# Loading 25 instead of 32 tap rows per channel group in the sampling stage of a deformable-convolution layer

**Profile.** How to read it: one execution, slowest core, us unless ns; L and a number is a source line. 1 busy time by engine, 2 the same in 40 slices (tenths; PEclk the granted TensorE clock), 3 DMA queues, 4 the chain that set the end, 5 groups by cost and what they waited for, 6 DMA issues and landing times. The chain is left out here.

```text
span 4889.3 us, 96481 instructions
## 1 busy us (share of the span) xinstructions
PE 3834.9 (78%) x33202; PEld 3201.9 (65%) x33202; DVE 2765.0 (57%) x5709; ACT 2152.3 (44%) x3576; POOL 1306.8 (27%) x1237
## 2 busy tenths in 40 slices
PE   7898889897446767666677669999999999996233
PEld 5666666665234555554666669999999999996222
DVE  1799999999623333333566655555555555553222
ACT  2355555554312222221222256666666666664222
POOL 0255554555501111111455500000000000002565
PEclk7999999998668777887555589999999999997555
DMA  3455555553267888886444444443443443434777
GB/s 108 133 162 161 168 169 165 166 163 121 69 183 216 223 220 222 223 222 192 133 138 140 140 149 142 139 156 135 141 154 134 150 146 135 158 136 129 246 246 244
DMA packets 526225, 803.75 MB, mean 164 GB/s; under 512 B 48282, under 2 KB 377852, under 8 KB 520820
## 3 DMA queue, kind: packets, MB, share of 16 engines
q1 hardware_dynamic: 418244, 497.19, 33.3%
q0 software_dynamic: 54000, 171.49, 10.7%
q10 hardware_dynamic: 53696, 131.29, 8.8%
HBM read 502.35 MB, written 297.47 MB: 164 GB/s over the span
## 5 line engine op out<-in xcount | busy, mean ns | idle before, releaser
L1545 DVE TENSOR_TENSOR h_split<-HM,h_split 128x512 fp32r<-128x512 f32 x568 | 386.8, 691 | 481.9 <-ACT h_split L1510 481.9
L1448 PE MATMUL psY<-w_split,h_split 128*128 128x256 f32 x2272 | 633.7, 279 | 0.0
L1449 PE MATMUL psY<-w_split,h_split 128*128 128x256 f32 x2272 | 627.7, 276 | 0.0
L1450 PE MATMUL psY<-w_split,h_split 128*128 128x256 f32 x2272 | 627.5, 276 | 0.0
L1528 ACT ACTIVATE HM<-psH,b_sb 128x512 f32<-128x512 f32 x568 | 390.6, 688 | 534.5 <-PE psH L1450 534.5
L442 DVE SCALAR_TENSOR_TENSOR psF<-XL,dw_sb,psF 128x512 f32<-128x512 f32 x768 | 547.3, 747 | 15.2 <-PE psF L404 14.0
L1435 POOL DMA_DIRECT2D ye<-Y x71 | 54.1, 762 | 1565.2 <-DVE Y L1572 1520.4
L1448 PE MATMUL psH<-x_split,w_split 128*128 128x512 f32 x1136 | 442.0, 389 | 8.1 <-DVE w_split L1545 8.1
L1450 PE MATMUL psH<-x_split,w_split 128*128 128x512 f32 x1136 | 448.1, 394 | 0.0
L1449 PE MATMUL psH<-x_split,w_split 128*128 128x512 f32 x1136 | 446.1, 393 | 0.0
L798 PE MATMUL psD<-A,V 120*32 120x48 f32 (+1 forms) x11264 | 202.1, 230 | 301.5 <-DMA V<-v_pad 189.0
(11 more groups left out here) (177 smaller groups left out, 7888.8 us busy)
## 6 DMA issues: line engine op xcount, KB each, us to landing
w_sb<-in_w SPq DMA_DIRECT2D x142, 1024.0 KB, 8.1
V<-v_pad SPq DMA_DIRECT2D x704, 120.0 KB
taps_t<-KB SPq DMA_DIRECT2D x64, 768.0 KB, 3.7
KT<-taps_t ACTq DMA_DIRECT2D x144, 288.0 KB, 6.9
xe<-zero ACTq DMA_DIRECT2D x40, 1024.0 KB
p_XR<-xe SPq DMA_DIRECT2D x71, 512.0 KB, 4.6
ye<-Y POOLq DMA_DIRECT2D x71, 512.0 KB, 4.4
X<-in_x SPq DMA_DIRECT2D x64, 512.0 KB, 5.1
```

What stands on the lines that cost most here:

```text
L1448: nc.tensor.matmul(out, a[0], b[0], start=start, stop=False)
L1449: nc.tensor.matmul(out, a[0], b[1], start=False, stop=False)
L1450: return nc.tensor.matmul(out, a[1], b[0], start=False, stop=stop)
L1545: return nc.vector.tensor_tensor(part, whole, high, ALU.subtract)
```

**Starting point.**

| what | value |
|---|---|
| median of 3 runs | 4902.97 us |
| profiled execution, its own time | 4890.89 us |
| its span | 4889.3 us |
| PE, DVE, ACT, POOL busy in the span | 78%, 57%, 44%, 27% |
| stage `deform`, first load to last store (timeline) | about 1366 to 2312 us |
| PE busy in that stage (windows) | 624.7 of 946 us |
| loads of `KT` in that stage | 192, in 144 of them 288 KB and in 48 of them 160 KB |
| loads of `V` in that stage | 704, 120 KB each |

**Reference program.**

```python
acc = corner(y0, x0, wy0 * wx0) + corner(y0, x1, wy0 * wx1) \
    + corner(y1, x0, wy1 * wx0) + corner(y1, x1, wy1 * wx1)     # bilinear, per group and tap
out = jnp.einsum('nglpc,nglp->nglc', acc.reshape(n, G, Lo, P, gc), m)
out = out.reshape(n, L, c) @ op_w.T + op_b
x = x + out
```

**Change tried.** Each load of `KT` brings the first 25 rows of a group's 32 and writes 25 partitions. The seven others of each part are cleared once, when the stage begins, by one memset of the whole of `KT` (96 partitions, two buffers), and the first loads wait for it.

```diff
-        w_in, sel_done = sem("w_in"), sem("sel_done")
+        w_in, sel_done, clear = sem("w_in"), sem("sel_done"), sem("clear")
...
+            nc.gpsimd.memset(KT[:], 0.0).then_inc(clear, 1)
             with pool.Fori(0, B) as n:
...
                 for r in range(PARTS):
-                    act.dma_start(KT[TAPP * r:TAPP * (r + 1), u % 2].rearrange("p g y w -> p g (y w)")[:, :, :size],
-                                  parts[n, r, h, :, :, c0:c0 + size]).then_inc(kt_in[u % 2], 16)
-
+                    act.dma_start(KT[TAPP * r:TAPP * r + TAPS, u % 2].rearrange("p g y w -> p g (y w)")[:, :, :size],
+                                  parts[n, r, h, :TAPS, :, c0:c0 + size]).then_inc(kt_in[u % 2], 16)
+
+            act.wait_ge(clear, 1)
             load_taps(0, 0)
             load_taps(0, 1)
```

**Effect.** New time over old: 1.0074, so slower.

| | median of the runs | runs |
|---|---|---|
| before | 4898.64 us | 4893.71 to 4904.24, 4 runs |
| after | 4930.0 us | 4925.83 to 4940.15, 4 runs |

The ratio is 1.0074, with a 95% interval of 1.0047 to 1.0101: slower by 36 us of 4898.64 by the ratio (the two medians are 31 us apart), where 275 were forecast. The profiled execution after the change took 4940.15 us and its span is 4938.6 us.

A forecast was written before the change was run, and what follows sets the result against it. Transfers on the DMA engines were taken to bound the sampling stage: the sum on five engines rises from 99 to 134 against a ceiling near 109, 217 to 334 us more, taken as 275, giving 5178 us, range 5080 to 5290 us.

The forecast's parts named there:

- 25 rows go over five engines: Taps' loads in the sampling stage: 25 rows divide over five engines at most, 32 over sixteen; 217 to 334 us more.
- The step that failed: Sampling stage: taps' share on each of five engines scaled from 23% to 58%, the sum from 99 to 134.
- a ceiling of 109: Most an engine can show, from value loads alone at 68.4% of sixteen engines, on ten engines; packets overlap by 1.09.
- some microseconds: The memset of the taps' buffer: claimed to add some microseconds, once.
- an even dealing: Rival for the taps' loads: 25 rows over all sixteen engines, up to 45 us back, 4860 us; over 0.2% faster: 0.06.

**Why the prediction had the cause right and the size wrong.**

**The cause: 25 rows go over five engines.** The prediction read from the value loads, which reach 68.4% of sixteen engines alone and no more, that a load is dealt out by its outer count, and that 25 rows would lie on five engines. That held, and it is the main cause of the measured loss. The same 25 rows, bytes and clearing, with the load cut into 24 rows and one, took 0.9976 of the time before (0.9963 to 0.9989), where the change took 1.0074 (1.0047 to 1.0101): 1.0% of the kernel, 48 us, hangs on how the rows are dealt: over five engines, five rows of a group on each, or over twelve with two rows each and three for the last row. Loads of 26 rows gave 0.9977. The 25 rows cut by groups, twice the loads on the same five engines, kept most of the loss (1.0043). A load of 31 rows, dealt to one engine, showed 6.6% of sixteen engines, and the kernel took 6540 us. The Trainium skill, "DMA: Bandwidth & Descriptors", section on why a DMA increments its semaphore by 16, says that the largest number up to 16 that divides the slowest dimension of both sides is the number of engines; the traces agree for 31 rows (one) and for the value loads (ten).

**How it reaches the end.** The values' ten engines also carry taps. After the change five of those carry more, and the values' part on them comes last; no trace names the engines, so this is read from rates. In a stretch with almost only value loads the kernel after moves 112 GB/s at a share of 30.9%, about half of the 219 GB/s and 68.0% of the kernel before. Between 1420 and 2290 us the values' queue held a share of 55% or more in 256 us before the change and in 50 us after; with the 25 rows cut into 24 and one it was 202 us again. An estimate of why the rate falls even where values run alone: issuing one load of 120 KB takes SyncE's queue 786 ns, so engines without a backlog get values at 156 GB/s in all, under the 223 of ten engines with work queued. TensorE waited 286.3 us for values, against 189.0 before and 150.9 with the rows cut into 24 and one.

**The step that failed: a packet's recorded time was taken for work of its engine.** The prediction scaled the taps' share of 23% by 25/32 and 16/5 to 58% on each of the five, 134 with the values and the residual, against 99 before and a ceiling of 109 (100 and a little overlap of packets), and got 217 to 334 us. The taps measured 12.0% of sixteen engines, 38% on each of the five, and the sum 106. With 106 in place of 134 the prediction's own working gives between nothing, as it is under the ceiling, and 946 x 106/99 - 946 = 67 us; the stage measured 40 us more. A packet of the taps took 127 ns on sixteen engines, 126 on fourteen, 118 on thirteen, 100 on nine, 94 on five and 89 on one (how many engines is read from the rows of a load, by the rule above; packets of 2304 bytes alone took 163, 164, 153, 124, 111 and 100 ns in the same order, so the mix of sizes isn't the reason). On sixteen with nothing beside them they moved 224 GB/s, 14 an engine, at a share of 95.7%; one engine alone moved 25. Much of the recorded time on sixteen engines was therefore not work of the engine itself but, as I read it, waiting on something that the engines share, and it went away when fewer took part. The values' packets, too, went from 55 to 50 ns.

**What the sum should have been.** An estimate by bytes, with the price at saturation from the kernel whose loads of 31 rows went to one engine. That engine carried 8.65 MB of values (704 loads of 120 KB on ten engines), 4.2 MB of the residual (176 transfers, 67 MB, on sixteen) and 48.8 MB of taps, 61.6 MB in a stage of 2612 us: 23.6 MB a millisecond. At that rate the busiest engine of the kernel before, with 16.0 MB, needs 678 us of its 960, 71%, not the 91% that the prediction's 99 of 109 gave it. After the change it has 20.7 MB and needs 877 us. Even that fits under the stage's 960, so by this estimate the busiest engine never set the time of the whole stage, and there was no reason for the stage to grow in proportion to its load. (Beside others an engine may do less than 23.6, so both times are the least that it needs.) What showed is 1000.6 us, 40 more in the profiled executions. That these 40 us are the part which the two buffers of values could not hide is not shown, as no run changed the buffers. The estimate also doesn't rank the other kernels: with 27 rows on nine engines the busiest one has 17.6 MB, more than before, and that kernel was the fastest. The Trainium skill, "Perfetto Trace Analysis", section on identifying the most-contended engine, says to use HBM utilization for the DMA engines instead of occupancy, since with sixteen of them occupancy misleads. The traces agree that it misleads: a share of 95.7% hid engines at 14 GB/s, where one alone moved 25.

**The other terms.** The memset and the wait for it cost 0.2% (1.0003 to 1.0037) when they were the only change, with loads of 32 rows; the prediction's "some microseconds" is within that. From there the 25 rows as 24 and one, with 25/32 of the taps' bytes, took off 0.4% (1.002 to 0.9976, 22 us), half of the 45 us that the prediction gave to an even dealing (its own sum, 5 of 99 of 946 us, is 48). So the loss splits into about 10 us for the clearing, 22 us off for the bytes, and 48 us on for the five engines, 36 in all; the first has an interval of 1 to 18 us, and the second holds the step from sixteen engines to twelve too.

**What stays open.** What the sixteen engines wait on with these loads isn't shown by any trace. Values alone on ten engines stop at 223 GB/s and taps alone on sixteen at 224, so that both loads end at one rate; with the residual beside them a stretch of 2 us in the kernel before (1566 to 1568 us) moved 356 GB/s, so it is no limit on all transfers together. Cutting the rows into loads of 16 and 9, or 16 and 11, took 1.007 and 1.0086 of the time before, with value packets of 58 to 61 ns, though no engine had more than two rows of a group; twice as many loads are not the reason, since the 25 rows cut by groups into twice the loads took 1.0043. Why that cut costs wasn't found, so rows that lie on more engines are not enough by themselves to be faster.

**What to carry to other kernels.**

Before a load is trimmed, see which engine counts divide its rows, and then measure, as two ways of dealing 25 rows over more engines came out 1% apart: 26 rows, 27, or 24 and one were faster than 32, and 25 in one load were slower, with the fewest bytes of all. To price a shift of load between DMA engines, begin with the bytes of each engine against the rate of one that is known to be saturated, and not with the recorded time of packets that run beside fifteen others; it gives the size of a step, not the order of close variants. When five of the values' ten engines got more taps, TensorE's waits for values went from 189.0 to 286.3 us, though the value loads themselves hadn't changed; so count the other queues' traffic on a load's engines too.

**What was not expected of the hardware.**

A load of 27 rows on nine engines took 0.9934 of the time before (0.9914 to 0.9954), clearly less than 28 rows on fourteen (0.9989, 0.9973 to 1.0005), with packets of 100 against 126 ns for the taps and 49 against 54 ns for the values. Here fewer engines for one stream were better for the others. It is one comparison, and the profiled execution with 27 rows was the slowest of its ten, so the cause stays open.

Over a stage in which it alone carried the taps, one engine moved 23.6 GB/s in a mix; with taps alone 25. The issue of a load of taps took less time on ScalarE's queue the fewer engines it went to: a median of 330 ns for sixteen engines, 320 for thirteen, 286 for nine, 272 for five. It isn't the number of rows, as the quickest issue of 31 rows, to one engine, took 233.
